# A fused expert layer on one core: 92 spare products ahead of the first rows, and matrix splits shared by quarters between VectorE and GpSimd

## Chip, cores and metric

The kernel runs on one core of a Trainium2 chip. The metric is the device time of one execution in microseconds (us). Three runs of the kernel before took 300.1, 300.26 and 300.85 us; their median is 300.26 us.

## What is computed

x is 2048 tokens of 512 numbers. Two layers follow each other, each with a layer norm ahead of it and a residual behind it:

```
x = x + L1(layernorm(x))      # each token belongs to one of 4 experts, by its token id
x = x + L2(layernorm(x))      # softmax over 8 experts, the 2 highest chosen

L1, token of expert e:  h = x @ C[e].T ;  y = (silu(h) * h) @ C[e].T     # C[e] is 512x512
L2, token, expert e:    gate * ((silu(x@G[e].T) * (x@U[e].T)) @ Dn[e].T + (x@A[e].T) @ B[e].T)
```

In L1 the same matrix (called ctx) is gate, up and down matrix. All is float32. The experts of L1 have 108, 119, 131 and 1690 tokens with these inputs.

## The kernel before

**Products.** A float32 product is made of three passes over rounded operands. Each operand is split in hi (rounded to fp32r by a copy on ScalarE) and lo (the rest: whole minus hi, a subtraction). The passes are hi by hi, hi by lo and lo by hi. So the four ctx matrices, 128 x 2048 numbers each (1024 KB), have to be split once before they are used: ScalarE writes ctx_hi (split_ctx_hi, L502), and VectorE (L726) or GpSimd (L413) writes ctx_lo. One such instruction of VectorE or GpSimd does half of one matrix (ctx_half, L268), an eighth of the whole work.

**Stages.** First a counting sort puts the tokens in the order of their L1 expert (up to 10 us). Then 19 steps (k from 0 to 18) of 128 rows of one expert each run L1, and the norm and routing for L2. With these inputs step 0 is expert 0, step 1 expert 1, steps 2 and 3 expert 2, and step 4 on expert 3. After them come 44 steps of pairs (token, expert) for L2. The engines work through lists written out by hand, each in its own fixed order, and wait for each other with semaphores.

**One step r of L1**, by engine:
- GpSimd gathers 128 rows of x (gather, L381: an indirect DMA that needs gather_row).
- VectorE takes mean and variance (statistics, L745: bn_stats L748, bn_aggr L752, var_eps L754).
- GpSimd computes rstd = var_eps ** -0.5 (inverse_deviation, L389, line L391).
- VectorE normalises (normalise, L757, line L762: xn).
- TensorE transposes (turn_x, L1120, line L1123), ScalarE writes xT_hi (hi_x, L507), VectorE xT_lo (lo_x, L765).
- TensorE makes h (l1_first, L1231: eight passes at L1223 and L1224, four at L1228), ScalarE takes silu (l1_silu, L515), VectorE multiplies (l1_gate, L774, line L777: act).
- TensorE transposes act (turn_act, L1126, line L1129), ScalarE writes aT_hi, VectorE aT_lo (lo_act, L770), and TensorE makes y (l1_second, L1249).

**TensorE's order.** After the sort come WARM products of no use (L1114, 40 of them), then turn_x(0), and the loop at L1338: turn_act(k-1), l1_first(k), turn_x(k+1), turn_x2(k-2), l1_second(k-1), route(k-2). turn_x(1) lies inside l1_first(0) and turn_act(0) inside l1_first(1).

**VectorE's order** (from L1001). Splits and statistics of the first steps, and constants() (L731, 11 small instructions). Then the loop at L1012. Its turn k has lo_act(k-1), then statistics(k+3) with normalise(k+2) put between bn_stats and bn_aggr, then l1_gate(k) and lo_x(k+1). So l1_gate(1) stands behind normalise(3), and that waits for rstd of row block 3.

**GpSimd's order** (from L442):

```
gather(0); gather(1); split_ctx(0, 1, ...)
inverse_deviation(0); gather(2); inverse_deviation(1); gather(3)
inverse_deviation(2); gather(4); gather(5)
split_ctx(3, 0, ...); split_ctx(3, 1, ...)
loop at L470, k = 0: inverse_deviation(3); k = 1: inverse_deviation(4); k = 2: gather(6) ...
```

**SyncE** loads the token ids and ctx_t of expert 0, 1, 2; expert 3 only once the first gather has landed (L327). Then come route_w and, after gather 5 has landed (L330), the matrices of L2 and 16 writes that fill tables in DRAM.

**PE's waits for ctx_lo** are in l1_first (L1234 to L1239), by a count of finished halves.

Of the kernel before, what the change touches and what calls it, by code (L numbers as in the profile page):

```python
# [5 lines left out]
F32 = mybir.dt.float32  # L6
# [4 lines left out]
ALU = mybir.AluOpType  # L11
# [3 lines left out]
P = 128  # L15
# [4 lines left out]
E1, VOCAB = 4, 25000  # L20
STEPS = TILES + E1 - 1
# [16 lines left out]
RSTD, MEAN, GATE, DEST = range(META)  # L38
# [46 lines left out]
UP_PIECES = 2 * KB  # L85
PIECES = UP_PIECES + E2
PIECE0 = 3
WARM = 40


def build(nc, x, token_ids, ctx_t, w_up, w_route, w_down, out):
    rows_a, rows_b = (nc.dram_tensor(n, [XROWS, ROW], F32, kind="Internal").ap() for n in ("rows_a", "rows_b"))

    with ExitStack() as stack:
        def sb(name, shape, dt=F32):
            return stack.enter_context(nc.sbuf_tensor(name, shape, dt))
# [4 lines left out]
        def sem(name):  # L101
            return stack.enter_context(nc.semaphore(name))
# [40 lines left out]
        var_eps, rstd = sb("var_eps", [P, 2]), sb("rstd", [P, 2])  # L143
        bn6_2, mean_var2 = sb("bn6_2", [P, 2, 6]), sb("mean_var2", [P, STEPS, 2])
        neg_mean2, var_eps2, rstd2 = (sb(n, [P, STEPS]) for n in ("neg_mean2", "var_eps2", "rstd2"))
        neg_half, neg_one, table_warm = sb("neg_half", [P, 1]), sb("neg_one", [P, 1]), sb("table_warm", [P, 1])

        logits, top8 = sb("logits", [P, STEPS, E2]), sb("top8", [P, STEPS, 8])
# [67 lines left out]
        def x2T_of(t):  # L216
# [10 lines left out]
        owners_ready, puts_ready, onehots_ready = sem("owners_ready"), sem("puts_ready"), sem("onehots_ready")  # L227
        slots_ready, rows_ready, fill_ready = sem("slots_ready"), sem("rows_ready"), sem("fill_ready")

        ctx_hi_ready, ctx_lo_half_ready, ctx_lo_ready = (  # L230
            sem(n) for n in ("ctx_hi_ready", "ctx_lo_half_ready", "ctx_lo_ready"))
        w2_hi_ready, w2_lo_ready = sem("w2_hi_ready"), sem("w2_lo_ready")

        x_landed = [sem(f"x_landed{i}") for i in range(XRING)]
# [33 lines left out]
        def ctx_half(e, half):  # L268
            blocks = slice(e * KB + half * KB // 2, e * KB + (half + 1) * KB // 2)
            start = e * CTX + half * HALF  # L270
            return (ctx_lo[:, blocks, :].rearrange("p k f -> p (k f)"), ctx_whole[:, start:start + HALF],
                    ctx_hi[:, blocks, :].rearrange("p k f -> p (k f)"))
# [49 lines left out]
        @block.sync  # L322
        def _(sp):
            sp.dma_start(ids, token_ids).then_inc(ids_landed, 16)
            for e in range(E1):
                if e == E1 - 1:
                    sp.wait_ge(x_landed[0], 16)  # L327
                sp.dma_start(ctx_whole[:, e * CTX:(e + 1) * CTX], ctx_t[:, e, :]).then_inc(ctx_landed[e], 16)
            sp.dma_start(route_w[:], w_route).then_inc(route_landed, 16)
            sp.wait_ge(x_landed[5], 16)  # L330
            for i in range(KB):
                blocks = slice(i * E2, (i + 1) * E2)
                sp.dma_start(up_whole[:, blocks, 1, :], w_up[:, blocks, :]).then_inc(up_landed, 16)
            sp.dma_start(down_whole[0:DK], w_down).then_inc(down_landed, 16)
            sp.wait_ge(fill_ready, 1)
            for row in (*range(0, DUMMY, CAP), DUMMY):
                rows = slice(row, row + P)
                sp.dma_start(rows_a[rows, :], fill_a).then_inc(filled, 16)
                sp.dma_start(rows_b[rows, :], fill_b).then_inc(filled, 16)

            def load_pair(s):
                if s >= ARING:
                    sp.wait_ge(stored[(s - ARING) % ORING], 16 * ((s - ARING) // ORING + 1))
                row = sp.value_load(listed[0:1, phase(s), 1, s % PHASE:s % PHASE + 1], min_val=0, max_val=DUMMY)
                sp.dma_start(pair_slot(s), (rows_a, rows_b)[phase(s)][bass.ds(row, P), :]).then_inc(pair_landed[s % ARING], 16)

            def wait_scattered(m, t):
                for i in range(RRING):
                    sp.wait_ge((scattered_a, scattered_b)[m][i], 16 * rec_users(i, t))

            sp.wait_ge(filled, 2 * 16 * (NB + 1))
            for part in range(len(EARLY_BATCH)):
                sp.wait_ge(lists_ready, part + 1)
                wait_scattered(0, BATCHES[EARLY_BATCH[part]][1])
                for s in range(PARTS[part], PARTS[part + 1]):
                    if s == EARLY - XSLOTS:
                        sp.wait_ge(x1_ready, PLACED)
                    load_pair(s)
            sp.wait_ge(y_ready, STEPS)
            sp.wait_ge(lists_ready, len(EARLY_BATCH) + 1)  # L360
            wait_scattered(0, STEPS)
            for s in range(EARLY, PAIRS):
                if s == PHASE:
                    wait_scattered(1, STEPS)
                load_pair(s)

        @block.gpsimd
        def _(pool):
# [2 lines left out]
            nc.gpsimd.iota(col[:], [[1, P]], base=0, channel_multiplier=0).then_inc(iotas_ready, 1)  # L371
            nc.gpsimd.iota(part[:], [[1, 1]], base=0, channel_multiplier=1).then_inc(iotas_ready, 1)
            nc.gpsimd.iota(token, [[1, TILES]], base=0, channel_multiplier=TILES).then_inc(iotas_ready, 1)
            nc.gpsimd.memset(fill_a[:, 0:DEST], 0.0)
            nc.gpsimd.memset(fill_a[:, META:ROW], 0.0)
            nc.gpsimd.memset(fill_a[:, DEST:DEST + 1].bitcast(I32), NOWHERE)
            nc.gpsimd.memset(fill_b[:, 0:D + DEST], 0.0)
# [32 lines left out]
                    in_=rec[:, rec_slot(t), cols], in_offset=None, bounds_check=XROWS - 1, oob_is_err=False,  # L410
                ).then_inc(done[rec_slot(t)], 16)

            def split_ctx(e, half, ready):  # L413
                pool.wait_ge(ctx_hi_ready, e + 1)
                lo, whole, hi = ctx_half(e, half)
                nc.gpsimd.tensor_tensor(lo, whole, hi.bitcast(F32), ALU.subtract).then_inc(ready, 1)

            def split_lo(n):
                pool.wait_ge(w2_hi_ready, n + 1)
# [25 lines left out]
                                    ALU.mult).then_inc(puts_ready, 1)  # L445
            pool.wait_ge(rows_ready, 2)
            gather(0)
            gather(1)
            split_ctx(0, 1, ctx_lo_half_ready)
            for r in range(2):  # L450
                inverse_deviation(r)
                gather(r + 2)
            inverse_deviation(2)
            gather(4)
            gather(5)
            pool.wait_ge(ctx_lo_ready, 2 * E1 - 3)
            for half in range(2):
                split_ctx(E1 - 1, half, ctx_lo_ready)

            def scatters(k):  # L460
                for b, (t0, t1) in enumerate(BATCHES[:3]):
# [36 lines left out]
        def _(sc):  # L498
# [100 lines left out]
                if PHASE <= i - 2 < PAIRS:  # L599
                    evict(i - 2)  # L600

            for e in range(E1 - 1):
                split_ctx_hi(e)
            hi_x(0)
            split_ctx_hi(E1 - 1)
            for k in range(STEPS):
                if k >= 1:
                    hi_act(k - 1)
# [50 lines left out]
        def _(dve):  # L659
# [63 lines left out]
            nc.vector.tensor_scalar(nowhere[:], sorted_f[:, 1, :], -float(NOWHERE), float(NOWHERE), ALU.mult,  # L723
                                    ALU.add).then_inc(rows_ready, 1)

            def split_ctx(e, half):  # L726
                dve.wait_ge(ctx_hi_ready, e + 1)
                lo, whole, hi = ctx_half(e, half)
                nc.vector.tensor_tensor(lo, whole, hi.bitcast(F32), ALU.subtract).then_inc(ctx_lo_ready, 1)

            def constants():  # L731
                for m in range(2):
# [265 lines left out]
                    if group[-1] == i + 2:  # L998
                        take_dest(group)

            split_ctx(0, 0)  # L1001
            split_ctx(1, 0)
            statistics(0)
            statistics(1, between=0)
            split_ctx(1, 1)
            lo_x(0)
            normalise(1)
            split_ctx(2, 0)
            statistics(2)
            split_ctx(2, 1)  # L1010
            constants()
            for k in range(STEPS):  # L1012
                if k >= 2:
                    residual(k - 2)
                    statistics2(k - 2)
                if k >= 1:
                    lo_act(k - 1)
                if k == STEPS - 1:
                    choose(k - 3)
                    owners(LAST - 1)  # L1020
                if k == BATCHES[EARLY_BATCH[0]][1] + 4:
                    early_list(0)
                if k + 3 < STEPS:
                    statistics(k + 3, between=k + 2)
                elif k + 2 < STEPS:
                    normalise(k + 2)
                l1_gate(k)
                if k + 1 < STEPS:
                    lo_x(k + 1)
                if 3 <= k < STEPS - 1:  # L1030
                    choose(k - 3)
                for b, (t0, t1) in enumerate(BATCHES):
                    if k == t1 + 3:
                        places(b)
                        exponents(b)
                        pair_gates(b)
                if k == BATCHES[EARLY_BATCH[0]][1] + 4:
                    take(0)
                    early_listed(0)
                for b, (t0, t1) in enumerate(BATCHES):  # L1040
                    if k == t1 + 2 and b < LAST - 1:
                        owners(b)
# [59 lines left out]
        def _(pe):  # L1102
# [128 lines left out]
            def l1_first(k, between=None):  # L1231
                to = p_a if k == 0 else p_h
                e, w = l1_matrix(k)
                if k == 0:  # L1234
                    pe.wait_ge(ctx_lo_half_ready, 1)
                if k <= 4:
                    pe.wait_ge(ctx_lo_ready, 2 * e + 1)
                elif k == 5:
                    pe.wait_ge(ctx_lo_ready, 2 * E1 - 1)  # L1239
                pe.wait_ge(xhi_ready, k + 1)  # L1240
                hi_passes(to[:], lambda i: xT_hi[:, blk(i)], KB, *w)
                if between is not None:
                    between()
                if k + 1 < STEPS:
                    load_step(k + 1)
                pe.wait_ge(xlo_ready, k + 1)
                lo_passes(to[:], lambda i: xT_lo[:, blk(i)], KB, w[0]).then_inc(h_ready, 1)
# [184 lines left out]
```

## Time and profile before

| | |
|---|---|
| time, median of 3 runs | 300.26 us |
| the profiled execution: own time | 301.15 us |
| the profiled execution: span of its instructions | 299.4 us |
| TensorE (PE) busy | 263.0 us, 88% of the span |
| VectorE (DVE) busy | 225.9 us, 75% |
| GpSimd (POOL) busy | 163.1 us, 54% |
| ScalarE (ACT) busy | 150.9 us, 50% |
| mean granted clock of TensorE | 0.955 of full speed |

The span runs from the first instruction to the last; the time of the execution is 1.75 us longer. Line numbers (L762) are those of the kernel before. A row of the timeline gives start, duration, engine, line, operation and how many instructions it merges; in brackets is the time that the engine sat idle before it and what ended it. "issue" means that the profile shows no releaser.

### The profile page before, as it was taken

The page shows a single profiled execution, that of the slowest core. Times are in us where ns is not written, and L with a number is a line of the kernel's source. Part 1 is how long each engine was busy: PE and PEld are TensorE (multiplying, and loading weights), DVE is VectorE, ACT ScalarE, POOL GpSimd, SP SyncE. Part 2 cuts the span into 40 slices and gives each one's busy share as a digit, 9 for nine tenths or more (in the row PEclk, how much of TensorE's full clock was granted, in tenths as well). Part 3 has the DMA queues.
Part 4 walks back from the last instruction along what each step waited for, and adds up shares of the span by engine and source line. Part 5 has one row for each costly group of instructions (what it writes and reads, how often), then busy time and mean ns, then how long its engine had stood idle before and what let it go on. Part 6 is the DMA issues. An engine that isn't in the chain of part 4 may idle for free. (4 is left out here: it accounts for less than half of the span.)

```text
span 299.4 us, 6154 instructions
## 1 busy us (share of the span) xinstructions
PE 263.0 (88%) x1653; PEld 224.8 (75%) x1653; DVE 225.9 (75%) x701; ACT 150.9 (50%) x375; POOL 163.1 (54%) x159
## 2 busy tenths in 40 slices
PE   0658899999999999999999999699999999999900
PEld 0546688888878887888887796568999998999700
DVE  7677767768988879877898969958999976666500
ACT  3532234543534454444443464325666688888810
POOL 3668523353348853884138880762444437776760
PEclk9959999999999999999999999959999999999965
DMA  7572999911123121441004864398777769999830
GB/s 266 197 230 84 265 254 354 293 36 33 37 67 132 72 72 35 148 172 35 2 0 177 250 249 145 114 295 277 242 216 185 201 151 145 225 219 115 109 43 0
DMA packets 23279, 45.97 MB, mean 154 GB/s; under 512 B 4540, under 2 KB 8636, under 8 KB 22656
## 3 DMA queue, kind: packets, MB, share of 16 engines
q0 software_dynamic: 9488, 21.84, 27.4%
q1 hardware_dynamic: 13760, 23.74, 27.2%
q8 instruction: 16, 0.26, 0.4%
q14 instruction: 15, 0.12, 0.2%
HBM read 24.49 MB, written 25.80 MB: 168 GB/s over the span
## 5 line engine op out<-in xcount | busy, mean ns | idle before, releaser
L436 POOL DMA_INDIRECT out<-pair_out,dest_now x37 | 48.9, 1322 | 32.5 <-DVE pair_out L983 12.2
L513 ACT ACTIVATE aT_hi<-p_aT 128x512 fp32r<-128x512 f32 x19 | 11.3, 597 | 54.2 <-PE p_aT L1129 54.2
L1223 PE MATMUL p_y<-ctx_hi,aT_hi 128*128 x76 | 31.6, 415 | 0.0
L1223 PE MATMUL p_h<-ctx_hi,xT_hi 128*128 x72 | 29.9, 416 | 1.4 <-ACT xT_hi L509 1.4
L384 POOL DMA_INDIRECT xin<-x,gather_row x19 | 20.2, 1061 | 18.6 <-DVE rec L785 14.4
L1224 PE MATMUL p_y<-ctx_lo,aT_hi 128*128 x76 | 30.0, 394 | 0.0
L1224 PE MATMUL p_h<-ctx_lo,xT_hi 128*128 x72 | 28.4, 394 | 0.0
L391 POOL TENSOR_TENSOR rstd<-var_eps,neg_half 128x1 f32<-128x1 f32 x19 | 12.7, 670 | 28.3 <-DVE var_eps L754 28.2
L408 POOL DMA_INDIRECT rows_a<-rec,dest x19 | 18.9, 996 | 12.0 <-DVE dest L861 6.9
L408 POOL DMA_INDIRECT rows_b<-rec,dest x19 | 18.7, 982 | 5.5 <-issue 4.9
L1315 PE MATMUL p_y<-down_hi,aT_hi 80*128 x44 | 21.6, 491 | 0.0
L574 ACT ACTIVATE gate<-t 128x64 f32<-128x64 f32 x44 | 11.3, 257 | 19.0 <-DVE t L965 19.0
L1228 PE MATMUL p_y<-ctx_hi,aT_lo 128*128 x76 | 20.8, 395 | 0.0
L785 DVE TENSOR_TENSOR rec<-p_y,xin 128x512 f32<-128x512 f32 x19 | 13.1, 689 | 9.4 <-PE p_y L1228 9.3
L1151 PEld LDWEIGHTS p_rt<-route_w,x2T 128*128 128x128 f32 x144 | 18.8, 191 | 1.5
L1228 PE MATMUL p_h<-ctx_hi,xT_lo 128*128 x72 | 19.7, 396 | 0.0
L524 ACT ACTIVATE rec<-rec,neg_mean 128x512 f32<-128x512 f32 x19 | 13.8, 724 | 11.8 <-DVE var_eps L794 11.5
L947 DVE TENSOR_TENSOR xT_odd<-p_a,xT_odd 128x512 fp32r<-128x512 f32 x22 | 15.0, 684 | 5.6 <-ACT xT_odd L561 5.6
L748 DVE BATCH_NORM_STATS2 bn<-xin 128x6 f32<-128x512 f32 x19 | 13.0, 686 | 7.6 <-DMA xin<-x,gather_row 7.6
L520 ACT ACTIVATE act<-p_h 128x512 f32<-128x512 f32 x18 | 10.7, 594 | 15.3 <-PE p_h L1228 15.3
L1318 PE MATMUL p_y<-down_hi,aT_lo 80*128 x44 | 17.9, 407 | 0.0
L1316 PE MATMUL p_y<-down_lo,aT_hi 80*128 x44 | 17.8, 405 | 0.0
(281 smaller groups left out, 782.6 us busy)
## 6 DMA issues: line engine op xcount, KB each, us to landing
whole<-ctx_t SPq DMA_DIRECT2D x4, 1024.0 KB, 6.4
pair_x_late<-rows_b SPq DMA_DIRECT2D x13, 258.0 KB, 3.9
pair_x_early<-rows_a SPq DMA_DIRECT2D x10, 258.0 KB, 3.8
whole<-w_up SPq DMA_DIRECT2D x4, 576.0 KB, 6.4
rows_a<-pair_x_early SPq DMA_DIRECT2D x8, 258.0 KB, 12.3
rows_b<-pair_x_early SPq DMA_DIRECT2D x8, 258.0 KB, 12.5
pair_x_late<-rows_a SPq DMA_DIRECT2D x8, 258.0 KB, 4.2
pair_x_early<-rows_b SPq DMA_DIRECT2D x7, 258.0 KB, 4.1
```

The source lines that it names most:

```text
L384: nc.gpsimd.indirect_dma_start(out=xin[:, r % XRING, :], out_offset=None, in_=x, in_offset=bass.IndirectOffsetOnAxis(ap=gather_row[:, r:r ...
L408: nc.gpsimd.indirect_dma_start(out=rows, out_offset=bass.IndirectOffsetOnAxis(ap=dest[:, t, m:m + 1], axis=0), in_=rec[:, rec_slot(t), col ...
L436: nc.gpsimd.indirect_dma_start(out=out, out_offset=bass.IndirectOffsetOnAxis(ap=rows, axis=0), in_=pair_out[:, s % ORING, :], in_offset=No ...
L524: nc.scalar.activation(record(t), record(t), ACT.Identity, bias=neg_mean2[:, t:t + 1]).then_inc(xc_ready, 1)
L947: nc.vector.tensor_tensor(x_lo(s), p_x[s % 2][:], x_hi(s).bitcast(F32), ALU.subtract).then_inc(lo2_ready, 1)
L1151: last = nc.tensor.matmul(p_rt[:, c:c + E2], x2T_of(t)[:, blk(i)], route_w[:, i * E2:(i + 1) * E2], start=(i == 0), stop=(i == KB - 1))
L1223: nc.tensor.matmul(to, hi(i), w_hi(i), start=(i == 0), stop=False)
L1224: nc.tensor.matmul(to, hi(i), w_lo(i), start=False, stop=False)
L1228: last = nc.tensor.matmul(to, lo(i), w_hi(i), start=False, stop=(i == blocks - 1))
L1315: nc.tensor.matmul(to, aT_hi[0:DK, cols], w[0], start=True, stop=False)
L1316: nc.tensor.matmul(to, aT_hi[0:DK, cols], w[1], start=False, stop=False)
L1318: nc.tensor.matmul(to, aT_lo[0:DK, cols], w[0], start=False, stop=True).then_inc(o_ready, 1)
```

## The change

TensorE makes 92 products of no use in place of 40. VectorE does constants() first, then waits until GpSimd has issued gather 0 (a small memset behind the gather signals it), then splits ctx of expert 0 whole; it splits expert 1 after normalise(1). GpSimd splits expert 2 between gather 3 and inverse_deviation(2), and expert 3 between gather 4 and gather 5. VectorE had five of the eight halves and has four; GpSimd had three and has four. l1_gate(0), lo_x(1), normalise(2) and statistics(3) are written out in this order. SyncE loads expert 3 with no wait, and ScalarE rounds it ahead of hi_x(0). The two engines count their splits in semaphores of their own.

```diff
-WARM = 40
+WARM = 92
@@ sync @@
             for e in range(E1):
-                if e == E1 - 1:
-                    sp.wait_ge(x_landed[0], 16)
                 sp.dma_start(ctx_whole[:, e * CTX:(e + 1) * CTX], ctx_t[:, e, :]).then_inc(ctx_landed[e], 16)
@@ gpsimd @@
-            nc.gpsimd.memset(fill_a[:, 0:DEST], 0.0)
+            nc.gpsimd.memset(fill_a[:, 0:DEST], 0.0).then_inc(ctx_lo_pool, 2)
...
-            def split_ctx(e, half, ready):
+            def split_ctx(e):
                 pool.wait_ge(ctx_hi_ready, e + 1)
-                lo, whole, hi = ctx_half(e, half)
-                nc.gpsimd.tensor_tensor(lo, whole, hi.bitcast(F32), ALU.subtract).then_inc(ready, 1)
+                for half in range(2):
+                    lo, whole, hi = ctx_half(e, half)
+                    last = nc.gpsimd.tensor_tensor(lo, whole, hi.bitcast(F32), ALU.subtract)
+                last.then_inc(ctx_lo_pool, 1)
...
             gather(0)
+            nc.gpsimd.memset(issue_mark[:], 0.0).then_inc(gather_issued, 1)
             gather(1)
-            split_ctx(0, 1, ctx_lo_half_ready)
             for r in range(2):
                 inverse_deviation(r)
                 gather(r + 2)
+            split_ctx(2)
             inverse_deviation(2)
             gather(4)
+            split_ctx(3)
             gather(5)
-            pool.wait_ge(ctx_lo_ready, 2 * E1 - 3)
-            for half in range(2):
-                split_ctx(E1 - 1, half, ctx_lo_ready)
@@ scalar @@
-            for e in range(E1 - 1):
+            for e in range(E1):
                 split_ctx_hi(e)
             hi_x(0)
-            split_ctx_hi(E1 - 1)
@@ vector @@
-            def split_ctx(e, half):
+            def split_ctx(e):
                 dve.wait_ge(ctx_hi_ready, e + 1)
-                lo, whole, hi = ctx_half(e, half)
-                nc.vector.tensor_tensor(lo, whole, hi.bitcast(F32), ALU.subtract).then_inc(ctx_lo_ready, 1)
+                for half in range(2):
+                    lo, whole, hi = ctx_half(e, half)
+                    last = nc.vector.tensor_tensor(lo, whole, hi.bitcast(F32), ALU.subtract)
+                last.then_inc(ctx_lo_dve, 1 if e == 0 else 3)
...
-            split_ctx(0, 0)
-            split_ctx(1, 0)
+            constants()
+            dve.wait_ge(gather_issued, 1)
+            split_ctx(0)
             statistics(0)
-            statistics(1, between=0)
-            split_ctx(1, 1)
+            normalise(0)
+            statistics(1)
             lo_x(0)
             normalise(1)
-            split_ctx(2, 0)
+            split_ctx(1)
             statistics(2)
-            split_ctx(2, 1)
-            constants()
-            for k in range(STEPS):
+            l1_gate(0)
+            lo_x(1)
+            normalise(2)
+            statistics(3)
+            for k in range(1, STEPS):
...
-                if k >= 1:
-                    lo_act(k - 1)
+                lo_act(k - 1)
@@ tensor, l1_first @@
-                if k == 0:
-                    pe.wait_ge(ctx_lo_half_ready, 1)
                 if k <= 4:
-                    pe.wait_ge(ctx_lo_ready, 2 * e + 1)
+                    pe.wait_ge(ctx_lo_dve, e + 1)
+                    pe.wait_ge(ctx_lo_pool, e + 1)
                 elif k == 5:
-                    pe.wait_ge(ctx_lo_ready, 2 * E1 - 1)
+                    pe.wait_ge(ctx_lo_dve, E1)
+                    pe.wait_ge(ctx_lo_pool, E1)
```

## Rows read from the trace of the kernel before

**Rows 1.** Windows: length, busy PE, PEld, DVE, ACT, POOL, PEclk, DMA share, GB/s

```profile
13.60:16.30 2.70, 0.00 (x0) 0.00 (x0) 1.10 (x4) 0.00 (x0) 2.67 (x3) 1.00 0.77 205
16.30:23.10 6.80, 4.64 (x12) 3.41 (x13) 5.68 (x10) 2.51 (x2) 3.82 (x4) 0.51 0.63 219
...
34.20:42.00 7.80, 7.80 (x45) 6.67 (x46) 6.06 (x14) 2.90 (x5) 1.56 (x2) 1.00 1.14 302
...
57.40:190.40 133.00, 130.00 (x789) 109.73 (x789) 112.41 (x372) 62.65 (x165) 74.46 (x75) 1.00 0.30 101
190.40:193.80 3.40, 1.80 (x14) 1.36 (x13) 3.23 (x17) 1.23 (x4) 2.49 (x4) 1.00 0.22 80
193.80:200.60 6.80, 6.80 (x26) 5.28 (x25) 3.41 (x11) 1.58 (x5) 5.28 (x6) 0.51 0.93 276
```

**Rows 2.** Timeline of TensorE, 9 to 36 us

```profile
9.48 4.04 PE L1115 MATMUL p_y<-below,ones 128*128 128x128 f16 x40
17.56 1.11 PE L1123 MATMUL p_xT<-ident,xn 128*128 128x128 f32 x4 [4.03 <-DVE xn L762]
...
20.16 0.63 PE L1224 MATMUL p_a<-ctx_lo,xT_hi 128*128 x1
...
21.01 0.63 PE L1224 MATMUL p_a<-ctx_lo,xT_hi 128*128 x1
...
29.41 0.60 PE L1123 MATMUL p_xT<-ident,xn 128*128 128x128 f32 x4
29.76 0.47 PE L1223 MATMUL p_y<-ctx_hi,aT_hi 128*128 x1
...
31.70 1.09 PE L1228 MATMUL p_y<-ctx_hi,aT_lo 128*128 x4
34.16 0.66 PE L1129 MATMUL p_aT<-ident,act 128*128 128x128 f32 x4 [1.37 <-DVE act L777]
...
35.12 0.39 PE L1223 MATMUL p_h<-ctx_hi,xT_hi 128*128 x1
...
35.58 0.39 PE L1223 MATMUL p_h<-ctx_hi,xT_hi 128*128 x1
```

**Rows 3.** Timeline of VectorE, 10 to 34 us

```profile
10.13 2.35 DVE L729 TENSOR_TENSOR ctx_lo<-whole,ctx_hi 128x1024 fp32r<-128x1024 f32 x2
14.72 0.69 DVE L748 BATCH_NORM_STATS2 bn<-xin 128x6 f32<-128x512 f32 x1 [2.24 <-DMA xin<-x,gather_row]
...
17.70 1.22 DVE L729 TENSOR_TENSOR ctx_lo<-whole,ctx_hi 128x1024 fp32r<-128x1024 f32 x1
...
22.20 0.69 DVE L748 BATCH_NORM_STATS2 bn<-xin 128x6 f32<-128x512 f32 x1 [0.58 <-DMA xin<-x,gather_row]
...
24.35 0.16 DVE L733 TENSOR_SCALAR region_row<-col 128x8 f32<-128x8 int32 x1
...
32.69 0.55 DVE L762 TENSOR_SCALAR xn<-xin,mean_var,rstd 128x512 f32<-128x512 f32 x1 [2.08 <-issue]
...
33.43 0.68 DVE L777 TENSOR_TENSOR act<-act,p_h 128x512 f32<-128x512 f32 x1
```

**Rows 4.** Timeline of GpSimd, 10 to 33 us

```profile
10.20 2.18 POOL L384 DMA_INDIRECT xin<-x,gather_row  x1 [2.13 <-DVE gather_row L721]
...
15.99 0.58 POOL L391 TENSOR_TENSOR rstd<-var_eps,neg_half 128x1 f32<-128x1 f32 x1
...
17.87 1.48 POOL L391 TENSOR_TENSOR rstd<-var_eps,neg_half 128x1 f32<-128x1 f32 x1
19.54 1.06 POOL L384 DMA_INDIRECT xin<-x,gather_row  x1 [0.19 <-issue]
23.38 1.47 POOL L391 TENSOR_TENSOR rstd<-var_eps,neg_half 128x1 f32<-128x1 f32 x1 [2.78 <-DVE var_eps L754]
26.34 0.95 POOL L384 DMA_INDIRECT xin<-x,gather_row  x1 [0.30 <-issue]
27.30 4.77 POOL L416 TENSOR_TENSOR ctx_lo<-whole,ctx_hi 128x1024 fp32r<-128x1024 f32 x2
32.01 0.58 POOL L391 TENSOR_TENSOR rstd<-var_eps,neg_half 128x1 f32<-128x1 f32 x1
```

More of the change, by code:

```diff
@@ L145, in build @@
         neg_mean2, var_eps2, rstd2 = (sb(n, [P, STEPS]) for n in ("neg_mean2", "var_eps2", "rstd2"))
+        issue_mark = sb("issue_mark", [P, 1])
         neg_half, neg_one, table_warm = sb("neg_half", [P, 1]), sb("neg_one", [P, 1]), sb("table_warm", [P, 1])
@@ L228, in build @@
         slots_ready, rows_ready, fill_ready = sem("slots_ready"), sem("rows_ready"), sem("fill_ready")
-        ctx_hi_ready, ctx_lo_half_ready, ctx_lo_ready = (
-            sem(n) for n in ("ctx_hi_ready", "ctx_lo_half_ready", "ctx_lo_ready"))
+        ctx_hi_ready, gather_issued = sem("ctx_hi_ready"), sem("gather_issued")
+        ctx_lo_dve, ctx_lo_pool = sem("ctx_lo_dve"), sem("ctx_lo_pool")
         w2_hi_ready, w2_lo_ready = sem("w2_hi_ready"), sem("w2_lo_ready")
```

## The prediction

> **What bounds the kernel now.** I read the windows first, then each engine's timeline around the last place where TensorE starves early on. From 34.2 to 42.0 us TensorE is busy for 7.80 of 7.80 us, and from 57.4 to 190.4 for 130.0 of 133.0 [rows 1]. The reader should see that from 34.16 on this is TensorE's kernel: an edit ahead of that is worth exactly what it moves the start of turn_act(1), the row at 34.16, and nothing else.
>
> That start has idle of 1.37 us in front, ended by VectorE's act [rows 2]. So TensorE's own front end does not set it. Backwards from it: l1_gate(1) starts at 33.43, behind normalise(3) at 32.69, before which VectorE sat idle 2.08 us [rows 3]. "issue" there hides who was late; GpSimd's timeline tells it. rstd of block 3 runs from 32.01 to 32.59, right behind two split halves of 4.77 us (27.30 to 32.07) [rows 4]. The rstd is a 0.58 us job stuck in GpSimd's queue. Further back, rstd of block 2 ends at 23.38 + 1.47 = 24.85, and it began late because block 2 landed only at 22.20 [rows 3, 4]. Between 24.85 and 32.59 GpSimd is never short of work: two gathers, two halves, one rstd, 7.74 us.
>
> So the chain is: rstd(2) ends at E2, then 7.74 us of GpSimd, then 0.10 to normalise(3), 0.74 to the gate, 0.73 to turn_act(1), together 9.31 us. E2 = 24.85 gives 34.16.
>
> **The change, part by part.**
>
> **Behind E2** the change keeps the content of the chain: gather 4, split of expert 3, gather 5, rstd(3). Only the order differs. One more seam between a gather and a compute instruction is 0.05 to 0.3 us; I take 0.1. So what counts is the new E2.
>
> **Up to rstd(1).** gather 0 took 2.18 us beside VectorE's splits; another one took 0.95 [rows 4]. With VectorE held back it ends at about 11.2, not 12.38. Block 0 landed 14.72 - 12.38 = 2.34 after its gather's end [rows 3, 4]. That would be 13.5 now, but the 1024 KB of expert 3 are on the queues at the same time: somewhere from 13.5 to 14.7. VectorE is busy until 14.0 anyway: the mark at about 11.6, then two halves, 2.35 [rows 3]. I take bn_stats(0) at 14.05. From there to the end of rstd is 16.57 - 14.72 = 1.85 [rows 3, 4]: 15.9. normalise(0) takes until 16.55 (0.10 + 0.55), bn_stats(1) starts at 16.6, and rstd(1) ends at 18.45. In the trace it ended at 17.87 + 1.48 = 19.35, as it was held by a split [rows 4]. constants() is 11 instructions like the 0.16 one [rows 3], at most 1.8 us, if none overlaps another; it lies beside gather 0. It ends by 12.0 at worst, 0.4 late.
>
> **Between rstd(1) and rstd(2)** lies the cost. gather 3 ends at 18.45 + 0.19 + 1.0 = 19.6 [rows 4]. Before, GpSimd then waited 2.78 us for block 2 [rows 4]; the new split of expert 2 begins in this hole, but it is 4.77 us long [rows 4]. Alone it ends at 24.4, and rstd(2), queued behind it, at 24.4 + 0.58 = 25.0. That is the lower bound: E2 + 0.15.
>
> It isn't alone. VectorE splits expert 1 from about 19.2 (normalise(1) and lo_x(0) come first, 0.55 and about 0.7) to 21.6. What happens when both engines work on such operands? A 128x1 rstd took 0.58 us, but 1.48 when issued 0.17 into VectorE's half and 1.47 when issued at 23.38 beside another; the first ended at 19.35, 0.43 behind the end of that half, 18.92 [rows 3, 4]. GpSimd waited for VectorE's instruction to end. If the split is held alike it starts at 21.6 and ends at 26.4, and E2 is 27.0: + 2.15. If the two take turns by halves, the total is the same: 2.44 + 4.77 from 19.2 on is 26.4. So the bounds are 0.15 (no hold) and 2.15 (hold in full), and above it a worse order, below. I take 2.15, as the nearest row, a two-input instruction of GpSimd beside this very split, is a hold in full.
>
> Of this the Trainium skill says (SBUF — State Buffer, "SBUF: two separate sides") that VectorE and GpSimd share one pair of ports under an exclusive lock: whichever starts first has it for its whole instruction. By that rule the hold is 2.0 us for sure; by the rows alone it is between 0 and 2.0.
>
> **Sum so far:** turn_act(1) moves by 2.15 + 0.1, about 2.2, to 36.4.
>
> **The 92 products.** The 40 took 4.04 us [rows 2]; 92 at this rate take 9.3, to 18.8. But the profile grants full clock ahead of 16.3 [rows 1], and at that level the last ones should be nearly twice as fast, which would put the end near 16.3. turn_x(0) is ready at 16.65, against 17.56. Step 0 ran at the low level: 4.64 us of PE work in 16.3 to 23.1 at a granted 0.51, and two passes took 21.01 - 20.16 = 0.85 against 35.58 - 35.12 = 0.46 later [rows 1, 2]. The change should bring step 0 forward by some 1.5 us and run it at full clock, some 1.6 more. I cost this gain at nothing: TensorE had 1.37 us idle already, and all it gains it waits longer for act(1). The Trainium skill (TensorE: Matmul & The Clock Gate, "Seeing it yourself") shows its stream of products doubling its rate once it is granted full clock; by that alone the change would gain its 3 us, which the queue of GpSimd forbids here.
>
> **What the longer wait does to the clock.** normalise(2) follows rstd(2) at 27.1, turn_x(2) is at 27.7, l1_second(0) starts at 28.05 and takes 31.70 + 1.09 - 29.76 = 3.03 [rows 2], until 31.1. Then TensorE has nothing until 36.4: 5.3 us. After the 40 products it stopped at 13.52; the granted clock fell to half at 16.3, 2.8 later, and stayed there for 6.8. From 190.4 to 193.8, with 1.80 of 3.40 us busy, it fell too, again for 6.8. The 1.37 us at 34.16 cost nothing [rows 1, 2]. So I expect a fall at 31.1 + 2.8 = 33.9 until 40.7, of which TensorE works 4.3 us, at 0.46/0.85 = 0.54 of its rate: 2.0 us lost. Bounds: 0 (no fall) and 6.8 x 0.46 = 3.1.
>
> **Costed at nothing:** ScalarE's rounding of expert 3 (ahead of the transposes it has nothing else to do); expert 3's earlier load, which beside block 0 costs under 1 us, covered by VectorE's split; the new waits of TensorE on the counts, as expert 2 is split by 26.4 and expert 3, first used at step 4, by 33. If the split of expert 1 slips behind GpSimd's, l1_first(1) waits until 24.0 or 26.4, which is still inside the time until 36.4. SyncE's loads behind gather 5 start 7 us later, as gather 5 now follows the split; their first user is at step 3, some 10 us on. I put 0 to 0.5 there.
>
> **Sum:** 2.2 + 2.0 = 4.2 us. On the profiled execution's 301.15 us that gives 305.35; this execution was 0.9 above the median of the runs, so on the median of 300.26 I forecast **304.5 us**.
>
> **The rivals.** A measurement of this kernel can tell about 0.3%, 0.9 us, from no change.
>
> **A, as above (0.46):** hold in full, and the clock falls. 303.5 to 305.8.
>
> **B, the hold without the fall (0.20):** 300.26 + 2.2 = 302.5. For it: 5.3 us of idle has no exact match in the trace. Against: 4.03 us had a fall [rows 2].
>
> **C, no hold (0.12):** big subtractions overlap freely and only the rstd, a power, is held. E2 + 0.15, turn_act(1) at 34.4. TensorE's l1_second(0) then ends at about 29.1, and idle of 5 us may still cost clock: 300.5 without, 302.5 with it.
>
> **D, the worse order (0.10):** GpSimd gets both halves ahead of VectorE's second or of both. The latter is what happens if the 92 products stay at the low level to 18.8, as lo_x(0) and so split 1 then come after 19.6. VectorE's split ends at 26.4 to 26.8, bn_stats(2) follows, and 1.85 later E2 is 28.3 to 28.7: + 3.4 to 3.9, with the clock 305.5 to 307.
>
> **E, the other side, faster (0.12):** the front end's gain carries through. Its place is the queue of GpSimd: if normalise(3) did not wait for the splits, TensorE would reach turn_act(1) on its own. with step 0 earlier by 1.5 and faster by 1.6, turn_x(2) could start at 26.3, where it started at 29.41; the work from there to the end of l1_second(0), 32.79 - 29.41 = 3.38 [rows 2], leads to 29.7, and turn_act(1) comes 4.5 us early: 295.8. It decides from the point where rstd(3) ends before 32.59. For that E2 has to come before 24.85, and without any hold I get 25.0. So it needs blocks 0 and 1 to land a microsecond sooner, or a split of GpSimd well under 2.4 us a half. Anything between gives 296 to 299.3. That the change doesn't do what it says is close to A: "between its gathers" is true only as far as GpSimd has holes there, and they are 2.78 us against 4.77.
>
> **How the numbers follow.** The likeliest case A gives 304.5. The range reaches from C at its lowest, 300.3, to D's middle, 306.3; outside are E and the top of D, under 2 in 10. Slower by over 0.3% (above 301.2): A, B, D and half of C, 0.82. Same: the other half of C, 0.06. Faster: 0.12.
>
> **What would show it.** Right: a split of 4.8 us on GpSimd that starts at 20.4 to 21.6 or stretches; rstd(2) ending near 27; rstd(3) near 34.9; turn_act(1) at 36.4 with some 5 us idle in front; granted clock at half somewhere from 34 to 41; and step 0 at full clock, 3 us early at its end, with nothing to show for it. Wrong: rstd(3) before 32.6, or turn_act(1) released by something other than act; the splits of both engines side by side at 1.22 and 2.4 us; or the fall at 193.8 gone, worth 3.1 us that I left as it was.

## The result, and the profile after

The changed kernel takes 305.11 us (median of 10 runs, 302.99 to 306.32), against 300.55 us (10 runs) of the kernel before on the same chips. The ratio is 1.0146, 95% interval 1.0119 to 1.0172: slower by 1.5%, or 4.4 us by the ratio (the two medians are 4.6 us apart). The forecast was 304.5 us.

The execution profiled first was a long one, 308.3 us. A second profiled execution of the same kernel (below as "once more") took 305.0 us. Of the 3.3 us between them 1.1 are there at turn_act(2), and the rest comes late, where the clock was down for 13.7 us in the first and 10.2 in the second. I lean on the early rows of GpSimd and VectorE, up to turn_act(1), which the second repeats to 0.05 us.

GpSimd's timeline of the changed kernel, to be read beside [rows 4]:

```profile
18.69 0.99 POOL L383 DMA_INDIRECT xin<-x,gather_row  x1 [0.19 <-issue]
19.71 4.70 POOL L416 TENSOR_TENSOR ctx_lo<-whole,ctx_hi 128x1024 fp32r<-128x1024 f32 x2
27.73 0.56 POOL L390 TENSOR_TENSOR rstd<-var_eps,neg_half 128x1 f32<-128x1 f32 x1 [3.32 <-DVE var_eps L755]
28.47 1.00 POOL L383 DMA_INDIRECT xin<-x,gather_row  x1 [0.19 <-issue]
29.50 4.68 POOL L416 TENSOR_TENSOR ctx_lo<-whole,ctx_hi 128x1024 fp32r<-128x1024 f32 x2
34.34 0.98 POOL L383 DMA_INDIRECT xin<-x,gather_row  x1 [0.16 <-issue]
35.56 0.56 POOL L390 TENSOR_TENSOR rstd<-var_eps,neg_half 128x1 f32<-128x1 f32 x1 [0.25 <-DVE var_eps L755]
```

rstd(2) ends at 28.29, where it ended at 24.85, and rstd(3) at 36.12, where it ended at 32.59. GpSimd's own split of expert 2 was not held: it started at once, at 19.71. But then GpSimd idled 3.32 us for VectorE. VectorE's timeline shows why:

```profile
16.28 0.55 DVE L763 TENSOR_SCALAR xn<-xin,mean_var,rstd 128x512 f32<-128x512 f32 x1 [0.70 <-POOL rstd L390]
...
18.82 0.54 DVE L763 TENSOR_SCALAR xn<-xin,mean_var,rstd 128x512 f32<-128x512 f32 x1
19.28 7.36 DVE L729 TENSOR_TENSOR ctx_lo<-whole,ctx_hi 128x1024 fp32r<-128x1024 f32 x2
26.56 0.68 DVE L749 BATCH_NORM_STATS2 bn<-xin 128x6 f32<-128x512 f32 x1
...
28.76 5.71 DVE L763 TENSOR_SCALAR xn<-xin,mean_var,rstd 128x512 f32<-128x512 f32 x1
...
37.46 0.68 DVE L778 TENSOR_TENSOR act<-act,p_h 128x512 f32<-128x512 f32 x1
```

Two halves of split 1 took 7.36 us in place of 2.35 [rows 3]; a view of the first half alone (count; least, median, most ns; first and last start) shows that it is this one that stretched:

```profile
L729 DVE TENSOR_TENSOR ctx_lo<-whole,ctx_hi x1: 6225/6225/6225, 19.3 to 19.3; 128x1024 fp32r<-128x1024 f32 x1
```

It ends at 25.5, 1.1 us behind the end of GpSimd's two halves (24.41). And normalise(2), 0.55 us elsewhere, took 5.71 us and ended at 34.47, 0.3 behind the end of split 3 (34.18). Such rows carry no idle time and no releaser: an engine that is held looks busy. That is why one looks at the duration of one instruction, and not at the busy share, which rose on VectorE from 225.9 to 236.3 us with four halves where it had five.

The same view of normalise in the kernel before shows that such a row stood there already:

```profile
L762 DVE TENSOR_SCALAR xn<-xin,mean_var,rstd x19: 536/547/2189, 17.0 to 146.8; 128x512 f32<-128x512 f32 x19
```

The longest of the 19, 2.19 us, starts at 91.92, and beside it GpSimd does a subtraction of 1.43 us for L2, from 92.38 to 93.81; this normalise ends at 94.11, again 0.3 us behind. A second one, at 123.58, took 1.99 us in the same way. The forecast used neither.

TensorE, to be read beside [rows 2]:

```profile
9.51 7.60 PE L1118 MATMUL p_y<-below,ones 128*128 128x128 f16 x92
16.94 0.61 PE L1126 MATMUL p_xT<-ident,xn 128*128 128x128 f32 x4
...
26.79 0.79 PE L1226 MATMUL p_h<-ctx_hi,xT_hi 128*128 x1 [4.79 <-DVE ctx_lo L729]
...
34.53 0.86 PE L1126 MATMUL p_xT<-ident,xn 128*128 128x128 f32 x4 [2.13 <-DVE xn L763]
...
39.39 0.60 PE L1132 MATMUL p_aT<-ident,act 128*128 128x128 f32 x4
...
47.11 0.63 PE L1132 MATMUL p_aT<-ident,act 128*128 128x128 f32 x4
```

turn_x(0) starts 0.6 us earlier and step 0 runs at full clock, as wanted (in the second profile the clock fell within step 0, to 0.50 from 20 to 22 us). Then l1_first(1) waits 4.79 us for VectorE's split, turn_x(2) comes at 34.53 where it came at 29.41, and turn_act(1) at 39.39 where it came at 34.16. It has no idle in front of it, as TensorE ran l1_second(0) largely at the low clock (0.50 from 36.3 to 38.2 us) and was itself the last. In the second profile it ran l1_second(0) at full clock, and turn_act(1) came at 38.20, released by act:

```profile
34.54 0.66 PE L1126 MATMUL p_xT<-ident,xn 128*128 128x128 f32 x4 [1.42 <-DVE xn L763]
38.20 0.66 PE L1132 MATMUL p_aT<-ident,act 128*128 128x128 f32 x4 [0.20 <-DVE act L778]
...
45.97 0.63 PE L1132 MATMUL p_aT<-ident,act 128*128 128x128 f32 x4
```

turn_act(2) stands at 45.97 against 41.93 before (34.16 plus the step of 7.77 us), 4.0 us later, and this execution was 3.9 us longer than the profiled one before. So a loss of this size is there by 46 us. It is not constant from there on: at the last turn_act it is 3.05 us (172.11 against 169.06), and the other 0.8 comes late, where this execution's clock was down for 10.2 us and the one before for 6.8.

### The profile page after: what moved, and what is told of

Same layout as the page of the kernel before. It is cut to its first block and busy times, and to the rows that moved or that the text cites. A ratio compares the mean times of both kernels' runs of the same rounds, so it can differ in the third digit from the quotient of the medians.

```text
span 306.2 us, 6257 instructions
## 1 busy us (share of the span) xinstructions
PE 269.3 (88%) x1705; PEld 231.8 (76%) x1705; DVE 236.3 (77%) x700; ACT 151.5 (49%) x375; POOL 164.2 (54%) x161
## 2 busy tenths in 40 slices
DMA packets 23279, 45.97 MB, mean 150 GB/s; under 512 B 4540, under 2 KB 8636, under 8 KB 22656
## 5 line engine op out<-in xcount | busy, mean ns | idle before, releaser
L1226 PE MATMUL p_h<-ctx_hi,xT_hi 128*128 x72 | 30.9, 429 | 4.8 <-DVE ctx_lo L729 4.8
L1226 PE MATMUL p_y<-ctx_hi,aT_hi 128*128 x76 | 32.6, 428 | 0.0
L1227 PE MATMUL p_y<-ctx_lo,aT_hi 128*128 x76 | 30.8, 405 | 0.0
L1227 PE MATMUL p_h<-ctx_lo,xT_hi 128*128 x72 | 29.3, 407 | 0.0
L390 POOL TENSOR_TENSOR rstd<-var_eps,neg_half 128x1 f32<-128x1 f32 x19 | 10.8, 571 | 27.5 <-DVE var_eps L755 27.5
L763 DVE TENSOR_SCALAR xn<-xin,mean_var,rstd 128x512 f32<-128x512 f32 x19 | 20.0, 1055 | 1.3 <-POOL rstd L390 0.7
L1226 PEld LDWEIGHTS p_h<-ctx_hi,xT_hi 128*128 128x128 f32 x72 | 14.1, 196 | 7.8 <-issue 5.2
L1154 PEld LDWEIGHTS p_rt<-route_w,x2T 128*128 128x128 f32 x144 | 18.8, 191 | 1.5
L948 DVE TENSOR_TENSOR xT_lo<-p_xT,xT_hi 128x512 fp32r<-128x512 f32 x22 | 15.1, 685 | 5.1 <-ACT xT_hi L561 5.1
```

What stands on the lines that cost most here:

```text
L763: nc.vector.tensor_scalar(xn[:, parity, :], xin[:, r % XRING, :], mean_var[:, parity, 0:1], rstd[:, parity:parity + 1], ALU.subtract, ALU. ...
L948: nc.vector.tensor_tensor(x_lo(s), p_x[s % 2][:], x_hi(s).bitcast(F32), ALU.subtract).then_inc(lo2_ready, 1)
L1154: last = nc.tensor.matmul(p_rt[:, c:c + E2], x2T_of(t)[:, blk(i)], route_w[:, i * E2:(i + 1) * E2], start=(i == 0), stop=(i == KB - 1))
L1226: nc.tensor.matmul(to, hi(i), w_hi(i), start=(i == 0), stop=False)
L1227: nc.tensor.matmul(to, hi(i), w_lo(i), start=False, stop=False)
```

## The experiments

Each ratio is to the kernel before, with its 95% interval. "Late" is the start of turn_act(1) and of turn_act(2) in us: the kernel before has 34.2 and 41.9, the changed one (once more) 38.2 and 46.0.

**The changed kernel once more.**

> The changed kernel once more, for a second profile of it. Holding theory (VectorE and GpSimd hold each other's instructions: split 1 on VectorE behind both halves of split 2 on GpSimd, normalise(2) behind split 3): split 1 on VectorE again takes about 7.4 us for its two halves in place of 2.4, normalise(2) over 5 us in place of 0.55, turn_act(1) starts at 38 to 39.5, ratio to the kernel before 1.012 to 1.017. Rival (the long instructions were an accident of one disturbed execution): 1.22 us a half, 0.55 us for normalise(2), turn_act(1) near 36.4.

305.1 us, ratio 1.0162 (1.0121 to 1.0203). Split 1 on VectorE 7.37 us, normalise(2) 5.71 us: no accident. The clock differs from the forecast. Windows of this profile (columns as in [rows 1]):

```profile
26.20:33.00 6.80, 6.20 (x16) 4.55 (x16) 6.73 (x7) 0.60 (x1) 5.05 (x4) 0.50 0.15 39
33.00:38.20 5.20, 3.58 (x18) 2.57 (x17) 5.06 (x11) 1.20 (x2) 3.28 (x4) 1.00 0.19 50
38.20:46.00 7.80, 7.80 (x45) 6.67 (x45) 6.06 (x14) 2.90 (x5) 1.56 (x2) 1.00 0.97 297
```

The clock fell behind the idle stretch ahead of l1_first(1), when TensorE had time to spare, and was back at full before turn_act(1), which still waited 0.20 us for act. Step 2 takes its 7.77 us. The fall cost nothing here. In the first profile the clock fell once more, ahead of l1_second(0), and that put turn_act(1) 1.2 us later. So one and the same kernel pays for the clock in this stretch in one execution and not in the other.

**40 products in the changed kernel.**

```diff
-WARM = 92
+WARM = 40
```

> The changed kernel with 40 spare products again. Holding theory: the front of TensorE is not what sets turn_act(1), so the time is that of the changed kernel within 0.5 us (ratio 1.013 to 1.018), with step 0 at the low clock. Rival (the 92 products are the harm, by late transposes or by what they do to the clock afterwards): the ratio falls to 1.005 or below.

Ratio 1.0181 (1.0138 to 1.0224): the 92 products are not the harm. turn_act(1) at 38.4. With step 0 slower, lo_x(0) came later, and now it was normalise(1) that was held, and split 1 took its 2.35 us behind it:

```profile
19.16 5.41 DVE L763 TENSOR_SCALAR xn<-xin,mean_var,rstd 128x512 f32<-128x512 f32 x1
24.49 2.35 DVE L729 TENSOR_TENSOR ctx_lo<-whole,ctx_hi 128x1024 fp32r<-128x1024 f32 x2
```

GpSimd's split starts at 19.60 here, 0.44 us behind this normalise(1), and at 19.71 in the changed kernel, 0.89 us behind the one at 18.82, which was not held. So a few tenths decide which instruction is caught, and the sum is nearly the same (rstd(2) ends at 28.49 in place of 28.29).

**92 products in the kernel before.**

```diff
-WARM = 40
+WARM = 92
```

> The kernel before with 92 spare products in place of 40, nothing else. If turn_act(1) is set by the queues of GpSimd and VectorE, step 0 runs at full clock and ends earlier, TensorE waits longer than 1.37 us for act(1), and the time stays: ratio 0.997 to 1.003. Rival (TensorE's front is worth something by itself): the time falls by 1.4 us or more, ratio 0.995 or less; rival (the products delay the transposes): the time rises by 1 us.

Ratio 0.9975 (0.9936 to 1.0015): no change that can be told. A gain of up to 0.64% isn't excluded, though not seen at turn_act(1):

```profile
35.18 0.66 PE L1129 MATMUL p_aT<-ident,act 128*128 128x128 f32 x4 [1.02 <-DVE act L777]
```

It is 1 us later than before, as block 2 landed at 23.25 in this execution, not at 22.20; what counts is still act. The idle ahead of it was expected to be over 1.37 us and is 1.02: l1_first(1) started only 0.36 us earlier (25.73 against 26.09), as it waited 3.04 us for VectorE's split, and the clock fell behind this wait (0.57 from 28 to 31 us). In this execution the front's gain is used up before it reaches act. The forecast's zero for it stands.

**The early load of expert 3 in the kernel before.**

```diff
-                if e == E1 - 1:
-                    sp.wait_ge(x_landed[0], 16)
...
-            for e in range(E1 - 1):
+            for e in range(E1):
                 split_ctx_hi(e)
             hi_x(0)
-            split_ctx_hi(E1 - 1)
```

> The kernel before with the early load of expert 3 alone (SyncE does not wait for gather 0, ScalarE rounds it ahead of hi_x(0)). Queue and holding theory: block 2 lands sooner than 22.2, rstd(2) ends up to 1.5 us earlier than 24.85, GpSimd's own split of expert 3 follows that much earlier, and turn_act(1) moves from 34.2 to 33 at most, where TensorE's own work bounds it: ratio 0.994 to 1.000. Rival (the load delays gather 0): slower, ratio over 1.002.

Ratio 0.9997 (0.9976 to 1.0018), no change. Block 2 was in time (bn_stats(2) at 21.34), turn_act(1) at 33.3 and turn_act(2) at 41.1, 0.9 us ahead, but the time doesn't show it. Nor is the lead surely the load's: in two runs below that leave the load as it was, bn_stats(2) started at 21.56 and 21.75. In this profile the clock was down 13.7 us late in the kernel, and whether there is a gain under such scatter stays open. The load is not where the 4 us went.

**Taking turns.** GpSimd's split of expert 2 waits for VectorE's split of expert 1.

```diff
+            pool.wait_ge(ctx_lo_dve, 4)
             split_ctx(2)
             inverse_deviation(2)
```

> The changed kernel with one wait more: GpSimd begins the split of expert 2 only when VectorE's split of expert 1 is done. Holding theory: split 1 takes 2.4 us from gather 3's end, l1_first(1) starts near 23 and not 26.8, rstd(2) ends near 27.5 and not 28.3, and normalise(2) is still held by split 3; the time falls by some 0.8 us, ratio near 1.012. If the order of the two engines doesn't matter, as the forecast had it, rstd(2) ends where it did and the time is unchanged.

GpSimd, then VectorE, then TensorE:

```profile
18.58 0.99 POOL L383 DMA_INDIRECT xin<-x,gather_row  x1 [0.19 <-issue]
21.64 4.71 POOL L416 TENSOR_TENSOR ctx_lo<-whole,ctx_hi 128x1024 fp32r<-128x1024 f32 x2 [2.07 <-DVE ctx_lo L730]
26.30 0.56 POOL L390 TENSOR_TENSOR rstd<-var_eps,neg_half 128x1 f32<-128x1 f32 x1
```

```profile
19.19 2.36 DVE L730 TENSOR_TENSOR ctx_lo<-whole,ctx_hi 128x1024 fp32r<-128x1024 f32 x2
...
26.90 0.55 DVE L764 TENSOR_SCALAR xn<-xin,mean_var,rstd 128x512 f32<-128x512 f32 x1 [3.10 <-POOL rstd L390]
```

```profile
23.21 0.49 PE L1227 MATMUL p_h<-ctx_hi,xT_hi 128*128 x1 [1.38 <-ACT xT_hi L510]
...
27.50 0.66 PE L1127 MATMUL p_xT<-ident,xn 128*128 128x128 f32 x4 [0.79 <-DVE xn L764]
36.35 1.12 PE L1133 MATMUL p_aT<-ident,act 128*128 128x128 f32 x4 [5.40 <-DVE act L779]
...
46.48 0.63 PE L1133 MATMUL p_aT<-ident,act 128*128 128x128 f32 x4
```

Nothing is held. Split 1 was issued 0.61 us into gather 3, as in the changed kernel (0.59), and took 2.36 us and not 7.36. normalise(2) was expected to be held still, and it wasn't: it came 1.44 us ahead of split 3, which starts at 28.34. rstd(2) ends at 26.86, turn_act(1) starts at 36.35. This is the forecast's picture to 0.15 us, with its 5.4 us of idle. And yet the ratio is 1.0151 (1.0104 to 1.0198), no better than the changed kernel. From turn_act(1) to turn_act(2) are 10.1 us in place of 7.8: the transposes take 1.12 us, the low clock. Against the second profile, 1.85 us are won at turn_act(1) and 2.4 lost to the clock behind it.

**The same, TensorE kept busy.** 80 products of no use fill the idle stretch.

```diff
                 if k >= 1:
                     l1_second(k - 1)
+                if k == 1:
+                    for _ in range(80):
+                        nc.tensor.matmul(p_y1[:, 0:P], ones[:], below[:], start=True, stop=True)
```

> The taking-turns kernel with 80 more spare products between l1_second(0) and turn_act(1), where TensorE idled 5.4 us. If the fall of the granted clock behind that idle stretch costs what it seems to, turn_act(1) stays near 36.4, the clock stays up, turn_act(2) comes 7.8 us later at 44.1 and not at 46.5, and the time falls by 2.4 us, ratio near 1.007. Rival (the clock there is worth nothing, something else stretches step 2): no change, ratio 1.015.

```profile
36.29 0.66 PE L1133 MATMUL p_aT<-ident,act 128*128 128x128 f32 x4 [0.93 <-DVE act L779]
...
44.06 0.63 PE L1133 MATMUL p_aT<-ident,act 128*128 128x128 f32 x4
```

turn_act(2) falls from 46.48 to 44.06, and the ratio from 1.0151 to 1.0075 (1.0049 to 1.0101). So the low clock behind 5.4 us of idle costs 2.4 us, and this is shown by taking it away, though the intervals of the two ratios only just clear each other.

**Split 3 behind normalise(2).**

```diff
             gather(4)
+            pool.wait_ge(xn_ready, 3)
             split_ctx(3)
```

> The changed kernel with one wait more: GpSimd begins the split of expert 3 only when normalise(2) is done. Holding theory: normalise(2) takes 0.55 us, turn_x(2) comes near 29.4 and not 34.5; turn_act(1) is then set by rstd(3) behind the split, near 37.7 and not 39.4, so the time falls by 1 to 2 us, ratio near 1.010. Rival (only the queue of GpSimd counts, normalise(2) had time to spare): no difference, or slower by the wait.

VectorE, then GpSimd, then TensorE:

```profile
28.56 0.54 DVE L764 TENSOR_SCALAR xn<-xin,mean_var,rstd 128x512 f32<-128x512 f32 x1
```

```profile
28.27 1.00 POOL L383 DMA_INDIRECT xin<-x,gather_row  x1 [0.19 <-issue]
29.30 4.75 POOL L416 TENSOR_TENSOR ctx_lo<-whole,ctx_hi 128x1024 fp32r<-128x1024 f32 x2
```

```profile
37.35 1.12 PE L1133 MATMUL p_aT<-ident,act 128*128 128x128 f32 x4 [2.49 <-DVE act L779]
...
46.50 0.64 PE L1133 MATMUL p_aT<-ident,act 128*128 128x128 f32 x4
```

normalise(2) takes 0.54 us again, beside the same gather, and turn_act(1) comes at 37.35, 0.85 earlier. The time did not follow: ratio 1.0154 (1.011 to 1.0199), where about 1.010 was expected. TensorE now idled 2.5 us right ahead of turn_act(1), the clock was down in step 2 (0.50 from 38 to 40 us), step 2 took 9.15 us in place of 7.77, and turn_act(2) is at 46.50. The expectation had left out the clock.

**In the kernel before: rstd(3) ahead of split 3.**

```diff
             gather(5)
+            inverse_deviation(3)
             pool.wait_ge(ctx_lo_ready, 2 * E1 - 3)
...
-                if k + 3 < STEPS:
+                if 1 <= k and k + 3 < STEPS:
                     inverse_deviation(k + 3)
```

> The kernel before with rstd(3) ahead of GpSimd's split of expert 3. Queue theory (only the 0.58 us rstd stuck behind 4.77 us of split counts): normalise(3) starts near 30.6, turn_act(1) near 32.8, time 1.3 us less. Holding theory (normalise itself is held while GpSimd subtracts): rstd(3) is ready near 28, but normalise(3) is held until the split ends near 32.7, turn_act(1) stays near 34.2, and the time is that of the kernel before, ratio 0.998 to 1.002.

GpSimd, then VectorE:

```profile
26.66 0.58 POOL L391 TENSOR_TENSOR rstd<-var_eps,neg_half 128x1 f32<-128x1 f32 x1
27.20 4.74 POOL L416 TENSOR_TENSOR ctx_lo<-whole,ctx_hi 128x1024 fp32r<-128x1024 f32 x2
```

```profile
30.45 1.79 DVE L763 TENSOR_SCALAR xn<-xin,mean_var,rstd 128x512 f32<-128x512 f32 x1
```

rstd(3) is done at 27.24, 5.3 us earlier than before, and normalise(3) gains little by it: it starts at 30.45, but ends only at 32.24, 0.3 behind the end of the split at 31.94. Held again, in the other kernel. turn_act(1) came at 33.16, where the theory of the hold had put it near 34.2 and that of the queue near 32.8, so the place alone does not decide between them. Block 2 was there earlier in this execution (bn_stats(2) at 21.56, not 22.20), and from its rstd(2), at 24.20, the forecast's chain of 9.31 us for the old order would have led to 33.5: the edit gave some 0.35 us, by this estimate. What decides is the 1.79 us of an instruction that takes 0.55. Ratio 0.9991 (0.9961 to 1.0021).

**The same, and split 3 behind normalise(3)** (one line more, pool.wait_ge(xn_ready, 4), ahead of the split).

> As the run before it, and GpSimd's split of expert 3 also waits until normalise(3) is done. Holding theory: normalise(3) near 30.6 takes 0.55 us, turn_act(1) comes near 32.8 with almost no idle ahead of it, and the time falls by 1.3 us, ratio near 0.9955. If normalise was not what held the run before, the two runs are alike.

```profile
31.00 0.55 DVE L764 TENSOR_SCALAR xn<-xin,mean_var,rstd 128x512 f32<-128x512 f32 x1
...
31.74 0.68 DVE L779 TENSOR_TENSOR act<-act,p_h 128x512 f32<-128x512 f32 x1
```

normalise(3) takes 0.55 us and turn_act(1) has no idle ahead of it, at 33.01. (GpSimd's split starts at 31.68, and act beside it takes its usual 0.68 us.) Against the run before it (33.16) that is little, as TensorE's own work had become the bound there: this execution's front was 0.5 us later. Ratio 0.997 (0.9934 to 1.0006). By the times alone the two runs can't be told apart; the durations 1.79 and 0.55 tell them apart.

**Expert 2 on VectorE, expert 3 on GpSimd**, in the changed kernel.

```diff
-            split_ctx(2)
             inverse_deviation(2)
             gather(4)
             split_ctx(3)
@@ vector @@
             normalise(2)
+            split_ctx(2)
             statistics(3)
...
```

The counts of the two semaphores, which follow from this, are left out.

> The changed kernel with the split of expert 2 on VectorE behind normalise(2), and only that of expert 3 on GpSimd, between gathers 4 and 5. Holding theory: rstd(2) ends near 24, but gather 4 and split 3 on GpSimd hold normalise(2) or the split of expert 2 until 29 to 30, and gate(1) waits for both; turn_act(1) near 36 to 37, ratio 1.005 to 1.012, slower than the kernel before although GpSimd has two halves where it had three. Rival (it is the amount of splitting on GpSimd that costs): with half of the changed kernel's share and less than the kernel before, ratio 0.995 or less.

```profile
24.07 5.71 DVE L762 TENSOR_SCALAR xn<-xin,mean_var,rstd 128x512 f32<-128x512 f32 x1
```

turn_act(1) at 35.77, 1.6 us later than in the kernel before; step 2 took 9.18 us (turn_act(2) at 44.95), as the clock was down again (0.50 from 36 to 38 us). Ratio 1.0048 (1.0022 to 1.0074). GpSimd does one half less than in the kernel before, and the kernel is still slower. It is not how much GpSimd subtracts, but beside what.

**All eight halves on VectorE.** As the last, and expert 3 in halves behind lo_x(2) and lo_x(3); GpSimd splits no matrix of L1.

```diff
...
+                if k in (1, 2):
+                    split_ctx(E1 - 1, [k - 1])
...
```

> The changed kernel with all eight halves on VectorE: expert 2 behind normalise(2), expert 3 in two halves behind lo_x(2) and lo_x(3); GpSimd has only gathers and rstds. Holding theory: no instruction is held, l1_first(1) starts near 23.2, rstd(2) ends near 23.3, rstd(3) near 28.6, turn_act(1) near 30.6, 3.5 us ahead of the kernel before: ratio 0.985 to 0.991, faster than both kernels. Rival (VectorE is too busy for four more halves): turn_act(1) at 33 or later, ratio 0.996 or more.

```profile
31.24 0.68 DVE L777 TENSOR_TENSOR act<-act,p_h 128x512 f32<-128x512 f32 x1
```

```profile
31.98 0.66 PE L1134 MATMUL p_aT<-ident,act 128*128 128x128 f32 x4 [0.30 <-DVE act L777]
```

297.24 us (8 runs), ratio 0.9868 (0.9824 to 0.9911): 1.3% or 4 us faster than the kernel before, and so faster than both kernels. From the changed kernel it differs in the splits alone. turn_act(1) at 31.98, where 30.6 was expected; block 1 landed 1 us later in this execution (bn_stats(1) at 17.77 against 16.74). The profile shows only half of the gain: turn_act(2) is at 40.36, 1.6 us ahead of the kernel before, and the last turn_act at 167.13, 1.9 ahead (169.06). It was the longest of the 8 runs, 299.95 us; where the others gain the rest is not shown. VectorE pays 1.22 us for what costs GpSimd 2.4 and, held, VectorE as well.

## Why the prediction was right, and where it was not

The sign and the size were right, and so was the place: the time is decided by when turn_act(1) starts, and the front gain of TensorE is worth nothing. The way there was not. GpSimd's queue was put down as what sets turn_act(1), with GpSimd's split held and GpSimd never short of work; what was held was VectorE, and GpSimd waited for it. Point by point:

- **The chain behind rstd(2)**, 7.74 us plus 0.1: measured 36.12 - 28.29 = 7.83. The number is right, though the last 0.25 us of it was a wait for var_eps(3) of VectorE, which stood behind the held normalise(2).
- **rstd(1)** at 18.45: measured 17.92 + 0.58 = 18.50. This is partly luck: block 0 was there at 14.48 and not at 14.05, so VectorE's split did not cover the early load of expert 3 (0.50 us of idle ahead of bn_stats(0)), and shorter steps behind it made up for that.
- **92 products**, end near 16.3, worth nothing: they ended at 17.1 and 16.2 in the two profiles, and both runs that change only their count found no difference. Right. Step 0 ended 2.7 us early in the first profile and 1.2 in the second, not 3, with nothing to show for it.
- **The hold.** That the two engines hold each other was right, the order was not. The forecast had VectorE's split first and GpSimd's held, rstd(2) at 27.0. Measured is the other order, rstd(2) at 28.29. It was rival D's, at the price given there (28.3), but D in full was tied to products that stay at the low level until 18.8, and they had ended by 17.1. The Trainium skill (SBUF — State Buffer, "SBUF: two separate sides") says of the shared ports: "whichever" instruction "starts first" has them. By the starts in the trace VectorE's half was first, 19.28 against 19.71, and it lost. The measurement decides.
- **normalise(2)** was put at 0.55 us. This is the other step that failed: I had looked only for two-input instructions, and it is a TENSOR_SCALAR with one tensor. It was held 5.2 us. The same page of the Trainium skill names, besides instructions with two SBUF inputs, those "in a 2-port perf mode"; the long row agrees with normalise being one, though no run here shows the mode itself.
- **The clock**, 2.0 us behind turn_act(1): not there in either profile of the changed kernel, where step 2 took 7.7 to 7.8 us. The idle of 5.3 us that it was to follow wasn't there either (0.20 us in the second profile, none in the first). The clock fell earlier: in the second profile in time that TensorE had to spare, in the first also in l1_second(0), at 1.2 us. In the taking-turns kernel, whose timeline is the forecast's, it came as put (0.50 from 36.3 to 40.8 us) and cost 2.4.

So 4.2 was summed from 2.2 + 2.0, and in the second profile turn_act(1) is 4.0 us late: 3.4 by rstd(2), 0.1 by the chain behind it, and 0.5 because VectorE, late behind the held normalise(2), began normalise(3) 0.60 us after rstd(3) and not 0.10. What was to cost 2.2 cost 4.0, what was to cost 2.0 cost nothing, and the two misses cancelled: that the number fits is luck. Of the signs that the forecast had named for itself, GpSimd's split starting late or stretched, rstd(2) near 27, rstd(3) near 34.9 and turn_act(1) at 36.4 behind 5 us of idle did not come; the clock was at half between 34 and 41 in the first profile only, and there ahead of turn_act(1). One sign that was to show it wrong did come in the first profile: a turn_act(1) that act did not release. That such different kernels (changed, 40 products, taking turns, split 3 later) have turn_act(2) at 46.0 to 46.5 (47.1 in the first profile) fits one reading: idle in one piece costs clock, idle broken up by held work costs directly.

Open: late in the kernel the clock was down for 6.8 to 17.1 us in sum, from profile to profile, in no order that I can tie to an edit. It may be what scatters the times; no run tested that.

## What to carry to other kernels

Before giving work to an idle engine, ask what it shares with the engine it relieves. A GpSimd subtraction of 2.4 us does not fill a hole if VectorE's next instruction is held until it ends; here the same work, all on the busier VectorE, won 1.3%. A wait (here on a semaphore) ahead of such work gives the short instructions that others wait for their own duration back; but none of the three runs that tried one was clearly faster for it, as the subtraction itself stayed in GpSimd's queue and the clock or TensorE's own work took the gain. And when an idle stretch of TensorE can't be removed, spare products in it can pay: here they gave back 2.4 us. Look in the trace of the kernel before for instructions that take far longer than others of their group: two stood there.

## What the runs showed of the hardware that I had not expected

- A 128x512 TENSOR_SCALAR from SBUF to SBUF on VectorE, 0.55 us, is held by GpSimd's subtraction until this ends plus 0.3 us: it took 5.71, 5.41 and 1.79 us in the runs above, and 2.19 us in the kernel before. bn_stats and the instructions with one operand in PSUM were not held: beside GpSimd's subtraction bn_stats took 0.68 us (at 29.93 in the kernel before), and act 0.68 (at 31.74 above).
- The hold begins before GpSimd's instruction starts by the trace. normalise(2), issued at 28.76 beside gather 4, had 0.7 us until split 3 at 29.50 and was held; with a semaphore wait between gather and split it was issued at 28.56 beside the same gather and took 0.54. Split 1 beside gather 3 shows the same, 7.36 us without and 2.36 with a wait behind the gather. So it is the subtraction queued behind the gather that holds, not the gather. It does not hold from the start of the gather: normalise(1), 0.89 us ahead of the split's start, was free, and normalise(2), 0.74 ahead, was held.
- Two subtractions of GpSimd in a row (4.70 us) let no instruction of VectorE in between them; VectorE's first half took 6.23 us.
